# Two-layer gated FFN: the second layer's narrow product from high and low parts instead of whole fp32

**Trace summary.** How to read it: one execution, slowest core, us unless ns; L and a number is a source line. 1 busy time by engine, 2 the same in 40 slices (tenths; PEclk the granted TensorE clock), 3 DMA queues, 4 the chain that set the end, 5 groups by cost and what they waited for, 6 DMA issues and landing times.

```text
span 72.5 us, 1215 instructions
## 1 busy us (share of the span) xinstructions
PE 69.5 (96%) x415; PEld 63.3 (87%) x415; DVE 44.8 (62%) x126; ACT 33.6 (46%) x89; POOL 10.7 (15%) x27
## 2 busy tenths in 40 slices
PE   5999999999999999999999999999999999999970
PEld 5679999999999999999988888898888888998860
DVE  2168896872770698895078995897694067303380
ACT  5143564643936820538992089739927960000000
POOL 2200000000997000006000060023007100000000
DMA  0889999999100000000000000000000013730356
GB/s 7 229 279 358 378 368 371 351 342 319 67 0 0 0 0 0 0 14 0 0 5 0 0 0 0 0 0 0 0 0 0 9 41 125 268 145 0 145 200 234
DMA packets 6389, 7.71 MB, mean 106 GB/s; under 512 B 752, under 2 KB 4592, under 8 KB 6384
## 3 DMA queue, kind: packets, MB, share of 16 engines
q1 hardware_dynamic: 6384, 7.65, 31.5%
HBM read 5.55 MB, written 2.10 MB: 105 GB/s over the span
## 4 chain that ended last, share of the span: by engine, by line
PE 96%; DVE 1%; issue 0%
PE bank L386 67%; PE bank L401 21%; PE bank L491 3%; PE bank L396 3%; PE bank L408 2%; DVE xT_sb L755 1%
## 5 line engine op out<-in xcount | busy, mean ns | idle before, releaser
L386 PE MATMUL bank<-F_hi,xT_hi 128*128 128x274 f32 (+2 forms) x68 | 22.6, 332 | 0.0
L386 PE MATMUL bank<-F_lo,xT_hi 128*128 128x274 f32 (+2 forms) x68 | 22.4, 330 | 0.0
L386 PE MATMUL bank<-F_hi,xT_lo 128*128 128x274 f32 (+2 forms) x68 | 22.4, 330 | 0.0
L386 PEld LDWEIGHTS bank<-F_hi,xT_lo 128*128 128x128 f32 x68 | 12.8, 188 | 1.1
L386 PEld LDWEIGHTS bank<-F_lo,xT_hi 128*128 128x128 f32 x68 | 12.8, 189 | 1.0
L386 PEld LDWEIGHTS bank<-F_hi,xT_hi 128*128 128x128 f32 x68 | 12.8, 188 | 1.0
L729 DVE TENSOR_TENSOR xT_sb<-bank,b_sb 128x512 f32<-128x512 f32 x7 | 4.8, 690 | 8.3 <-PE bank L386 8.2
L401 PE MATMUL bank<-M2T_hi,W_lo 128*128 128x240 f32 (+1 forms) x32 | 9.4, 321 | 0.0
L282 ACT COPY hgT<-W_sb 32x128 f32<-32x128 f32 x24 | 7.1, 297 | 4.1 <-DVE W_sb L668 3.5
L282 ACT COPY M2T_sb<-W_sb 32x128 f32<-32x128 f32 x24 | 7.1, 297 | 3.8 <-DVE W_sb L668 3.2
L401 PE MATMUL bank<-M2T_lo,W_hi 128*128 128x240 f32 (+1 forms) x32 | 8.7, 325 | 0.0
(11 more groups left out here) (89 smaller groups left out, 94.1 us busy)
## 6 DMA issues: line engine op xcount, KB each, us to landing
xT_sb<-in_xT_dram SPq DMA_DIRECT2D x4, 512.0 KB, 6.9
out_dram<-xT_sb SPq DMA_DIRECT2D x7, 256.0 KB, 2.0
W_sb<-in_W_dram SPq DMA_DIRECT2D x4, 256.0 KB, 4.0
M2T_sb<-in_M2T_dram SPq DMA_DIRECT2D x4, 205.0 KB, 4.3
M2T_sb<-in_M2T_dram SPq DMA_DIRECT2D x4, 120.0 KB, 3.9
M1T_sb<-in_M1T_dram SPq DMA_DIRECT2D x1, 272.0 KB, 5.6
B_sb<-in_B_dram SPq DMA_DIRECT2D x1, 256.0 KB, 8.3
B2T_sb<-in_B2T_dram SPq DMA_DIRECT2D x1, 256.0 KB, 5.5
```

What stands on the lines that cost most here:

```text
L386: mm = nc.tensor.matmul(dst, lhsT, rhs, start=first and n == 0, stop=last and n == len(terms) - 1)
```

**Starting point.**

- time, median of 3 runs: 74.12 us (73.86 to 74.14)
- profiled execution, its own time: 73.82 us
- its span: 72.5 us
- granted TensorE clock, mean: 1.00
- TensorE busy: 69.5 us (96%)
- VectorE busy: 44.8 us (62%)
- ScalarE busy: 33.6 us (46%)
- GpSimd busy: 10.7 us (15%)
- chain that ended last: 96% TensorE, of which the fp32 narrow product (line 491) 3%

**Reference program.**

```python
# layer 1: x (1024 tokens x 512), W, Wr (8 experts), A (8 x 16 x 512), B
base = x @ W.T
logits = x @ Wr.T + 5.0 * one_hot(itok)          # top 2 of 8, softmax of the two
y = base + 2.0 * einsum('bter,bte,eor->bto', x @ A.T, gates, B)
# layer 2: W_base, b_base, W_gate, W_thr, b_thr, A, B
prob = softmax(y @ W_gate.T)
adapted = prob - sigmoid(y @ W_thr.T + b_thr) / 8
weights = relu(adapted); weights /= sum(weights) (1 where the sum is 0)
out = x + (y @ W_base.T + b_base) + 2.0 * einsum('ner,ne,eor->no', y @ A.T, weights, B)
```

**Modification.** The narrow columns of G are kept as a high and a low part (`Gn_hi`, `Gn_lo`) instead of one fp32 copy, and each tile of the product with hgT is three fp32r passes (high by high, high by low, low by high) instead of one fp32 product. So each `y2_group` also waits for hgT's low part. VectorE forms the low part of group 0 inside the layer 1 gates of group 1, ahead of their wait for the exponential, and that of group 1 inside the layer 2 gates of group 0, ahead of the multiplication that makes hw. The first `y2_group` moves behind the second wide x product. A spacer is 10 words smaller, since the two new tiles take 138 words more.

```diff
--- before.py
+++ after.py
@@ -39,7 +39,7 @@
 EXP_FINITE = 87.0
 WARM_UP = 16
 BEFORE_F = 42
-BEFORE_HGT = 106
+BEFORE_HGT = 96
 NARROW_PART = 240
 
 
@@ -104,7 +104,8 @@
         F_lo = sb("F_lo", [P, K, F_ROW], F32R)[:, :, F_ROW - NF:F_ROW]
         B1_hi = sb("B1_hi", [P, Q, ER], F32R)
         B1_lo = sb("B1_lo", [P, Q, ER], F32R)
-        G_narrow = sb("G_narrow", [P, N2])
+        Gn_hi = sb("Gn_hi", [P, N2], F32R)
+        Gn_lo = sb("Gn_lo", [P, N2], F32R)
         sb("before_hgT", [P, BEFORE_HGT])
         hgT = sb("hgT", [P, T * P])
         hgT_hi = sb("hgT_hi", [P, T * P], F32R)
@@ -160,11 +161,11 @@
 
         f_mm, xn_mm, g_mm, y2_mm, out_mm = map(sem, ("f_mm", "xn_mm", "g_mm", "y2_mm", "out_mm"))
 
-        m2_hi, m1_hi, x_hi, f_hi, xn_sc, gn_sc, g_hi, hg_hi, hw_hi, exp1, exp2 = map(sem, (
-            "m2_hi", "m1_hi", "x_hi", "f_hi", "xn_sc", "gn_sc", "g_hi", "hg_hi", "hw_hi", "exp1", "exp2"))
-
-        w_hi, w_lo, m2_lo, m1_lo, x_lo, f_lo, g_lo, hg_lo, hw_lo = map(sem, (
-            "w_hi", "w_lo", "m2_lo", "m1_lo", "x_lo", "f_lo", "g_lo", "hg_lo", "hw_lo"))
+        m2_hi, m1_hi, x_hi, f_hi, xn_sc, gn_hi, g_hi, hg_hi, hw_hi, exp1, exp2 = map(sem, (
+            "m2_hi", "m1_hi", "x_hi", "f_hi", "xn_sc", "gn_hi", "g_hi", "hg_hi", "hw_hi", "exp1", "exp2"))
+
+        w_hi, w_lo, m2_lo, m1_lo, x_lo, f_lo, gn_lo, g_lo, hg_lo, hw_lo = map(sem, (
+            "w_hi", "w_lo", "m2_lo", "m1_lo", "x_lo", "f_lo", "gn_lo", "g_lo", "hg_lo", "hw_lo"))
         gap_set, hg_sq_set, y2_set, shift_set, hw_sq_set, out_set, step_done = map(sem, (
             "gap_set", "hg_sq_set", "y2_set", "shift_set", "hw_sq_set", "out_set", "step_done"))
         hg_on_act, hg_on_pool, hw_on_act, hw_on_pool = map(sem, ("hg_on_act", "hg_on_pool", "hw_on_act", "hw_on_pool"))
@@ -353,7 +354,7 @@
             exp_gap(0)
 
             act.wait_ge(g_mm, 1)
-            copy(G_narrow[:, :], bank[G_BANK[0]][:, 0:N2]).then_inc(gn_sc, 1)
+            copy(Gn_hi[:, :], bank[G_BANK[0]][:, 0:N2]).then_inc(gn_hi, 1)
             copy(G_hi[:, 0:CUT - N2], bank[G_BANK[0]][:, N2:CUT]).then_inc(g_hi, 1)
             act.wait_ge(g_mm, 2)
             copy(G_hi[:, CUT - N2:O], bank[G_BANK[1]][:, 0:N2 + O - CUT]).then_inc(g_hi, 1)
@@ -478,9 +479,8 @@
 
             def y2_group(g):
 
-                pe.wait_ge(gn_sc, 1)
-                pe.wait_ge(hg_on_act, len(ON_ACT) * (g + 1))
-                pe.wait_ge(hg_on_pool, len(ON_POOL) * (g + 1))
+                pe.wait_ge(gn_lo, 1)
+                pe.wait_ge(hg_lo, g + 1)
                 for j in range(g * GROUP // PAIR, (g + 1) * GROUP // PAIR):
 
                     if j < 2:
@@ -488,8 +488,9 @@
                     else:
                         pe.wait_ge(y2_set, j - 1)
                     for i in range(PAIR):
-                        last = nc.tensor.matmul(bank[Y2_BANK[j % 2]][:, i * N2:(i + 1) * N2],
-                                                hgT[:, tok(PAIR * j + i)], G_narrow[:, :], start=True, stop=True)
+                        t = PAIR * j + i
+                        last = product(bank[Y2_BANK[j % 2]][:, i * N2:(i + 1) * N2],
+                                       three(hgT_hi[:, tok(t)], hgT_lo[:, tok(t)], Gn_hi[:, :], Gn_lo[:, :]))
                     last.then_inc(y2_mm, 1)
 
             def x_part(dst, t, cols):
@@ -543,8 +544,8 @@
             for t in range(GROUP, T):
                 x_narrow(t)
             out_x(0)
+            out_x(1)
             y2_group(0)
-            out_x(1)
             out_x(2)
             out_x(3)
             y2_group(1)
@@ -629,7 +630,7 @@
             dve.wait_ge(iota_set, 1)
             link(nc.vector.tensor_tensor(spoken[:, :, :], over_experts(itok_sb[:, :]), expert[:, :, :], ALU.is_equal))
 
-            def layer1_gates(g):
+            def layer1_gates(g, between=lambda: None):
 
                 s = slice(g * GROUP, (g + 1) * GROUP)
                 dve.wait_ge(xn_sc, (g + 1) * GROUP)
@@ -650,6 +651,7 @@
                 link(nc.vector.tensor_tensor(ranked2[:, s, :], tied2[:, s, :], rank[:, s, :], ALU.mult))
                 link(nc.vector.tensor_reduce(pick2[:, s], ranked2[:, s, :], AX.X, ALU.max))
                 link(nc.vector.tensor_tensor(second[:, s, :], rank[:, s, :], over_experts(pick2[:, s]), ALU.is_equal))
+                between()
                 dve.wait_ge(exp1, g + 1)
 
                 link(nc.vector.tensor_scalar(esum[:, s], egap[:, s], 1.0, 1.0 / SCALING, ALU.add, ALU.mult))
@@ -700,7 +702,7 @@
                 nc.vector.tensor_tensor(shifted[:, s, 0:E], y2[:, s, ER:ER + E], over_experts(top[:, s]),
                                         ALU.subtract).then_inc(shift_set, 1)
 
-            def layer2_gates(g):
+            def layer2_gates(g, between=lambda: None):
 
                 s = slice(g * GROUP, (g + 1) * GROUP)
                 dve.wait_ge(exp2, g + 1)
@@ -730,18 +733,18 @@
                                         ALU.add).then_inc(out_set, 1)
 
             layer1_gates(0)
+            dve.wait_ge(gn_hi, 1)
             dve.wait_ge(g_hi, 1)
+            minus(Gn_lo[:, :], bank[G_BANK[0]][:, 0:N2], Gn_hi[:, :]).then_inc(gn_lo, 1)
             minus(G_lo[:, 0:CUT - N2], bank[G_BANK[0]][:, N2:CUT], G_hi[:, 0:CUT - N2]).then_inc(g_lo, 1)
             dve.wait_ge(g_hi, 2)
             minus(G_lo[:, CUT - N2:O], bank[G_BANK[1]][:, 0:N2 + O - CUT], G_hi[:, CUT - N2:O]).then_inc(g_lo, 1)
-            layer1_gates(1)
+            layer1_gates(1, lambda: hgT_low(0))
             y2_sum(0)
             layer2_shift(0)
-            hgT_low(0)
-            layer2_gates(0)
+            layer2_gates(0, lambda: hgT_low(1))
             y2_sum(1)
             layer2_shift(1)
-            hgT_low(1)
             layer2_gates(1)
             hwT_low(0)
             dve.wait_ge(ld_b, 16)
```

**Outcome.** The edit cost 2.2% of the run time.

| | before | changed |
|---|---|---|
| time, median | 74.12 us (73.86 to 74.20, 5 runs) | 75.10 us (74.61 to 75.72, 5 runs) |
| ratio to before | | 1.0217 (95% interval 1.017 to 1.0264) |
| profiled execution, its own time | 73.82 us | 74.90 us |
| its span | 72.5 us | 73.6 us |
| granted TensorE clock, mean | 1.00 | 1.00 |

The changed kernel is slower. Where most of the variation arises is answered there as well.

The account below looks back on a forecast made before the run. TensorE was taken to bound this stretch, VectorE and ScalarE having slack. A start of group 1 later by 1.25 us, with its own cost about 0, gave 75.35 us; 74.9 to 75.8 eight times in ten, slower 0.91.

Parts of the forecast that it names:

- The wait for the second low part: TensorE before group 1: hgT's second low part ready near 48.15 us, group starts near 48.4 instead of 47.13, +1.25 us.
- The term for the weight load: Before group 1 on TensorE: after the low part is ready, the weights still have to load, estimated at 0.2 us.
- That the first group's own cost vanishes in the wait: TensorE, group 0: its own extra cost disappears in the wait before group 1; only group 1's adds 0 to 0.4 us.
- The price of a split pass: Narrow groups on TensorE: 12 split passes cost 0.78 to 1.36 us, so -0.2 to +0.4 us a group, likeliest about 0.
- Nothing given back, nothing more lost behind it: Behind group 1: the second layer's gates slip by about as much as TensorE, so no further gain or loss.
- The sum: Whole kernel: the terms together make +1.25 us, giving 75.35 us.
- The rival: Wait shrinks to some 0.4 us, two cheaper groups give 0.35 back: 74.2 us; chances: faster 0.03, same 0.06.

**Why the forecast of a slower kernel was right, and which terms were off.**

**The main cause.** The changed kernel is 1.59 us longer between the start of TensorE's wide x products and its first low-rank product (22.57 us against 20.98, and 22.58 when profiled again), and this accounts for all of the change: the profiled time less this stretch and less the time before it is 17.56 us in both kernels. Two parts add up. A narrow group of 12 split passes takes 1.34 us, where the 8 fp32 passes took 0.95; with as many passes, the third of each product reading hgT's high part, and no wait for the low part, the stretch was 0.80 us over before, 0.40 a group. And TensorE stands 0.73 us before the second group for hgT's second low part, and that group, started from a standstill, is 0.07 us longer than the first; taking the wait away shortened the stretch by 0.79. Two groups at 0.39, 0.73 and 0.07 make 1.58 of the 1.59.

**The wait for the second low part: right in mechanism, and in size nearly.** The forecast was that the first low part, put into VectorE's layer 1 gates of group 1, delays everything behind it by 0.65 us (measured 0.61), and that the second is ready near 48.15 us, 12.87 behind the start of the wide x products (measured 12.86). With the first low part back in VectorE's idle time behind layer 2's shift (and group 0 doing without it) the wait of 0.73 us fell to 0.13 and the stretch to 21.95 us. The product was forecast to start 0.25 us later still, mostly for loading weights; it started 0.11 after the low part. So the second group starts 1.12 us later than before instead of 1.25. The term for the weight load, 0.2 us, had no row beside it. A load is recorded with 0.19 us, but the product starts 0.04 behind the start of its load (47.70 to 47.74), so the forecast start lies 0.14 us too far behind the low part.

**That the first group's own cost vanishes in the wait: right.** With the fp32 product put back in the changed schedule, group 0 was 0.39 us shorter, yet group 1 started at the same distance (12.96 us against 12.97) and TensorE stood 1.11 us instead of 0.73. That run gained 0.41 us of the stretch, which is group 1's.

**The price of a split pass: this step failed.** The bounds were 1.36 us for a group (by the 240-column passes at 0.113 us) and 0.78 (scaled to 138 columns), and the forecast took about 0.95, no change, as likeliest. Measured were 1.34 us a group, 0.112 us a pass, the upper bound: 102 columns less saved 0.001 us. The fp32 products of 138 columns took 0.119 us for each of their passes (0.95 for 8), and 12 passes of 0.112 in place of 8 of 0.119 are the 0.39 us more. In the changed kernel's record of weight loads the starts are 0.11 us apart as well (47.70, 47.81, 47.92), while behind wide passes they come every 0.227. Between 138 and 240 columns, then, the number of columns does not set the price of a split pass here. That the weight load sets it is the likely reading, but not shown: no run varied the load by itself, and a fixed cost of another kind would give the same spacing. The Trainium skill, page "TensorE: Matmul & The Clock Gate", section "LDWEIGHTS (loading the stationary operand)", gives the load as the number of weight columns divided by 1.2, in ns, whatever the rows; that makes 107 ns for the 128 columns here, an estimate. The spacing in the trace, 112 ns, is near it and 5 ns above.

**Nothing given back, nothing more lost behind it: right.** Group 1 and what follows up to the low-rank products take 0.47 us more than before (9.60 against 9.13 from the group's start), and all but 0.01 of that is the group itself: from the second wide pass behind it to the first low-rank product it is 7.96 us (49.38 to 57.34) against 7.95 (48.31 to 56.26). The second layer's gates of the second group slipped by about 1.2 us, and hw's first low part was complete 1.4 us before TensorE needed it. That slack is not large: with the second group one wide tile (2.72 us) later the first wait went, but TensorE stood 0.44 us before its first low-rank product, and the stretch was 22.19 us.

**The sum.** 1.25 us were forecast, made of 1.25 of later start and about 0 for group 1. The stretch says 1.12 + 0.47 = 1.59. The first comparison gave medians of 75.10 and 74.12 us, the second 75.46 and 73.53 us. The two lie on both sides of 1.59, because the stages ahead vary by execution: TensorE came to the wide x products at 34.77 us in one profiled execution of the changed kernel and at 35.32 in the other, and the times of the two (74.90 and 75.45 us) differ by the same 0.55. By the stretch alone the time would have been 74.12 + 1.59 = 75.71 us; that the forecast 75.35 lies within 0.25 us of both medians of the changed kernel is in part luck with these stages, since its sum was 0.34 us short. The rival, new vector work hidden in latencies and passes priced by columns alone, 74.2 us, failed in both its conditions.

**What to carry to other kernels.**

Price a narrow matmul pass by the spacing of passes measured near its width, and don't scale that by its columns: the four fp32 products of a group, 138 columns wide, were 8 passes of 0.119 us, three split passes each made them 12 of 0.112, and that is a loss. When a product gets a new operand, look at when the chain that makes it can deliver: work put into a chain of dependent small operations delays everything behind it, here TensorE. The same operation in an idle gap of the same engine took 0.6 us off TensorE's wait; but there it came too late for the first group's product, which had to do without it in that run. To judge a change in a late stage, compare the stretch between two fixed points of the traces, and not only medians, if the stages ahead vary by half as much as the change is worth.

**What the runs showed of the hardware that was not expected.**

- A GpSimd subtraction of two SBUF tiles (1.28 us) held up a VectorE operation that also reads two SBUF tiles: 1.22 us instead of 0.19, ending 0.06 us behind it. With the subtraction on VectorE the same operation took 0.19 us. The Trainium skill, page "SBUF — State Buffer", section "Who interferes with whom", says that a VectorE instruction with two SBUF inputs contends with a GpSimd instruction that reads SBUF, and calls the sharing of their port pair an exclusive lock; the run agrees, as the VectorE operation ended just behind GpSimd's.
- TensorE restarted quickly after standing: 0.10 to 0.15 us from the end of the VectorE operation that it waited for to the start of the product, in six executions (0.11 in the changed kernel's, 47.63 to 47.74).
- From the first 240-column pass to the first one of 410 columns, twelve passes, it was 1.76 us in the changed kernel's first profile (4.13 to 5.89) and 2.68 us with the wait for the low part taken away (4.15 to 6.83), with a granted clock of 1.00, the level of 2.4 GHz, recorded in both. From that 410-column pass to the first wide x product it was 28.78 to 28.88 us in all eight profiled executions, so nearly all of the spread of the times arises before it. Its cause stays open.
